# Row statistics counted in the layer that updates the rows, and constants loaded in a layer's beginning

**Profiler page.** The page is one execution under the profiler, slowest core; times in us unless marked ns, Lnnn a source line. Parts: engine busy times, 40 slices in busy tenths (PEclk is TensorE's granted clock), DMA queues, the critical chain, the costliest instruction groups (busy, mean ns, idle before and its releaser), DMA issues. The chain is left out here.

```text
span 2810.4 us, 97775 instructions
## 1 busy us (share of the span) xinstructions
PE 2415.3 (86%) x38790; PEld 1883.3 (67%) x38790; DVE 2202.5 (78%) x4938; ACT 1940.2 (69%) x4321; POOL 1633.4 (58%) x1710
## 2 busy tenths in 40 slices
PE   3999999999955999994969999999993888757997
PEld 2777777777733777772547787877772666655665
DVE  4899999999974999985346777787775888666775
ACT  2788888888846999981437777777773666445665
POOL 3777777777723455541007666666653777565665
PEclk9999999999976999997989999999996999858999
DMA  5222222222100000000012222222310000041111
GB/s 155 68 72 72 71 72 72 74 73 73 51 16 1 2 1 1 1 1 32 1 33 86 64 85 72 78 84 66 85 52 22 17 17 15 19 137 32 43 45 34
DMA packets 126748, 140.20 MB, mean 50 GB/s; under 512 B 17568, under 2 KB 115648, under 8 KB 125152
## 3 DMA queue, kind: packets, MB, share of 16 engines
q1 hardware_dynamic: 118448, 123.60, 14.9%
q0 software_dynamic: 3744, 10.31, 1.2%
q10 hardware_dynamic: 4112, 0.07, 0.1%
HBM read 123.78 MB, written 10.16 MB: 48 GB/s over the span
## 5 line engine op out<-in xcount | busy, mean ns | idle before, releaser
L2110 DVE TENSOR_TENSOR_SCAN m_s<-m_a,m_psBx 128x2048 f32<-128x2048 f32 x64 | 282.7, 4418 | 21.6 <-PE m_psBx L1885 18.7
L1397 DVE SCALAR_TENSOR_TENSOR ew_w<-x_psS,ew_w 128x1024 f16<-128x1024 f32 x128 | 156.3, 1221 | 135.5 <-ACT ew_w L1298 135.5
L676 ACT ACTIVATE x_prob<-x_prob,x_low 128x257 f32<-128x257 f32 x512 | 254.4, 512 | 4.6 <-DVE x_low L802 3.0
L1896 PE MATMUL m_psS<-m_s,all_ident 128*128 128x256 f32 x1024 | 237.8, 386 | 0.9 <-DVE m_s L2110 0.9
L1896 PEld LDWEIGHTS m_psS<-m_s,all_ident 128*128 128x128 f32 x1024 | 190.3, 191 | 43.1 <-issue 18.2
L802 DVE CUSTOM_DVE_ANT_0 x_prob<-x_psS,x_masked,x_prob 128x256 f32<-128x256 f32 x512 | 216.2, 478 | 1.8 <-PE x_psS L558 1.6
L2017 ACT ACTIVATE m_a<-m_dt,m_rate 128x248 f32<-128x248 f32 x512 | 205.8, 489 | 5.0 <-DVE m_s L2110 4.6
L691 ACT ACTIVATE x_kh<-x_psK,x_bk 128x256 f16<-128x256 f32 x256 | 107.5, 470 | 132.9 <-PE x_psK L442 132.9
L1118 PE MATMUL x_psV<-x_wvh,ew_w 128*128 128x256 f16 x1024 | 189.8, 274 | 0.2 <-issue 0.2
L1118 PE MATMUL x_psK<-ew_w,x_wkh 128*128 128x256 f16 x1024 | 176.7, 275 | 3.6 <-POOL ew_w L1071 3.0
L817 DVE SCALAR_TENSOR_TENSOR x_pTl<-x_psT,x_pTh 128x512 f16<-128x512 f32 x256 | 163.5, 679 | 0.5 <-ACT x_pTh L684 0.5
(11 more groups left out here) (539 smaller groups left out, 9009.1 us busy)
## 6 DMA issues: line engine op xcount, KB each, us to landing
x_ctx<-in_ctxT SPq DMA_DIRECT2D x64, 1024.0 KB, 7.0
x_mraw<-in_mask SPq DMA_DIRECT2D x128, 128.5 KB, 2.8
x_stage<-in_L_ffn_w SPq DMA_DIRECT2D x32, 256.0 KB, 3.7
e1r_stage<-in_L_ffn_w SPq DMA_DIRECT2D x8, 1024.0 KB, 5.1
all_xres<-in_x SPq DMA_DIRECT2D x1, 4096.0 KB, 14.5
ew_w<-x_vx SPq DMA_DIRECT2D x128, 32.0 KB, 5.7
e_x<-all_xres SPq DMA_DIRECT2D x32, 128.0 KB, 1.9
x_vxr<-x_vx SPq DMA_DIRECT2D x96, 8.0 KB, 2.3
```

The source lines that it names most:

```text
L676: act.activation(prob[c % 4][:, h, :], prob[c % 4][:, h, :], ACT.Exp, bias=low[c % 4][:, h:h + 1], scale=-1.0, accum_out=sm[c % 2][:, h:h ...
L1397: dve.scalar_tensor_tensor(pT[c % 4][1][:].rearrange("p r k n -> p (r k n)"), psS[c % 2][:], PS, pT[c % 4][0][:].rearrange("p r k n -> p ( ...
L1896: last = pe.matmul(psS[:, h * ST:(h + 1) * ST], con["ident"][:], S[h][:, :, m, :], start=m == 0, stop=m == NS - 1)
L2110: dve.tensor_tensor_scan(rows(S), rows(A), psBx[:], 0.0, ALU.mult, ALU.add).then_inc(scan_done, 1)
```

**Starting point.**

| | us |
|---|---|
| median of 3 runs (2813.34 to 2813.99) | 2813.55 |
| the profiled execution | 2812.27 |
| its span | 2810.4 |
| busy in the span: TensorE / VectorE / ScalarE / GpSimd | 2415.3 / 2202.5 / 1940.2 / 1633.4 |

**Task.**

```python
def _layernorm(x, axis=-1): ...   # (x - mean) / sqrt(var + eps) over the 256 features
x = x + _L0_xattn_ref(_layernorm(x), ctx_1024, ctx_1024, mask, ...)   # "x0": softmax cross attention
x = x + _L0_attn_ref(_layernorm(x), ...)      # "m0": state-space layer (conv, scan over 32 steps, gate)
x = x + _L0_ffn_ref(_layernorm(x), ...)       # "f0": feed-forward, 256 -> 1024 -> 256, second weights in 8 bits
x = x + _L1_xattn_ref(_layernorm(x), ctx_1024, ctx_1024, ...)         # "x1": sigmoid cross attention
x = x + _L1_attn_ref(_layernorm(x), ...)      # "a1": self attention with a position bias
x = x + _L1_ffn_ref(_layernorm(x), ...)       # "e1": 8 experts, one per row
```

**Modification.**

`begin_layer` no longer takes the statistics in four of its five uses. Instead, VectorE counts each tile in the layer that updates it, some steps after the update, into one buffer that lives through the program; `begin_layer` waits for the 32 counts and does the finish alone. In these four layers' beginnings ScalarE makes the high half straight from the loaded weights in one pass, and the low halves move from GpSimd to VectorE, behind the finish. Three layers hand `begin_layer` further work: the second cross attention and the feed-forward their constants' loads (with the feed-forward's rounding of its second weights), the state-space layer its constants' loads, the clearing of its two arrays and its decay rates. In the second cross attention's tail the split of one weight quarter moves between the counts.

```diff
-def begin_layer(nc, name, xres, norm, pairs):
-
+def begin_layer(nc, name, xres, norm, pairs, early=None):
+
+
+    counted, early = norm["counted"].get(name), early or {}
 
     with ExitStack() as ctx:
         sp = Space(nc, ctx, name)
         stage = [sp.sb(f"stage{n}", list(h.shape), F32) for n, (_, h, _, _) in enumerate(pairs)]
         landed = [sp.sem(f"landed{n}") for n in range(len(pairs))]
         scaled, hi_done, lo_done = sp.sem("scaled"), sp.sem("hi_done"), sp.sem("lo_done")
-        statistics = Statistics(sp)
+        statistics = Statistics(sp, norm["stats"])
         block = ctx.enter_context(nc.Block())
 
         @block.sync
         def _(sync):
             for n, (w, h, _, _) in enumerate(pairs):
                 sync.dma_start(stage[n][:], w.rearrange("(c p) o -> p c o", p=h.shape[0])).then_inc(landed[n], 16)
+            if "sync" in early:
+                early["sync"](sync)
 
         @block.scalar
         def _(act):
             for n, (_, h, _, scale) in enumerate(pairs):
                 act.wait_ge(landed[n], 16)
-                act.activation(stage[n][:], stage[n][:], ACT.Copy, scale=scale).then_inc(scaled, 1)
-                act.wait_ge(scaled, n + 1)
-                act.activation(h[:], stage[n][:], ACT.Copy).then_inc(hi_done, 1)
+                if counted:
+                    act.activation(h[:], stage[n][:], ACT.Copy, scale=scale).then_inc(hi_done, 1)
+                else:
+                    act.activation(stage[n][:], stage[n][:], ACT.Copy, scale=scale).then_inc(scaled, 1)
+                    act.wait_ge(scaled, n + 1)
+                    act.activation(h[:], stage[n][:], ACT.Copy).then_inc(hi_done, 1)
+            if "scalar" in early:
+                early["scalar"](act)
 
         @block.gpsimd
         def _(pool):
-            for n, (_, h, lo, _) in enumerate(pairs):
-                pool.wait_ge(hi_done, n + 1)
-                pool.tensor_tensor(lo[:], stage[n][:], h[:], ALU.subtract).then_inc(lo_done, 1)
-            pool.wait_ge(lo_done, len(pairs))
+            if not counted:
+                for n, (_, h, lo, _) in enumerate(pairs):
+                    pool.wait_ge(hi_done, n + 1)
+                    pool.tensor_tensor(lo[:], stage[n][:], h[:], ALU.subtract).then_inc(lo_done, 1)
+                pool.wait_ge(lo_done, len(pairs))
+            if "gpsimd" in early:
+                early["gpsimd"](pool)
 
         @block.vector
         def _(dve):
-            statistics(dve, xres, norm)
+            if not counted:
+                statistics(dve, xres, norm)
+            else:
+                dve.wait_ge(counted, NT)
+                statistics.finish(dve, norm)
+                for n, (_, h, lo, scale) in enumerate(pairs):
+                    dve.wait_ge(hi_done, n + 1)
+                    dve.scalar_tensor_tensor(lo[:], stage[n][:], scale, h[:], ALU.mult, ALU.subtract).then_inc(lo_done, 1)
+                dve.wait_ge(lo_done, len(pairs))
+            if "vector" in early:
+                early["vector"](dve)
+
+
+def count_rows(dve, xres, norm, layer, ready, n, g):
+
+    dve.wait_ge(ready, n)
+    dve.bn_stats(norm["stats"][:, g * 6:(g + 1) * 6], xres[:, g * D:(g + 1) * D]).then_inc(norm["counted"][layer], 1)
...
 # softmax_attention ("x0"), VectorE, in the loop and behind it
+                    if j == 0 and exists(i, c, -8):
+                        g = i * 2 + c // 4 - 2
+                        count_rows(dve, xres, norm, "m0w", x_done, g + 1, g)
...
+            count_rows(dve, xres, norm, "m0w", x_done, NT - 1, NT - 2)
             lo_ob(LASTI, 1)
             residual(LASTI, 1)
+            count_rows(dve, xres, norm, "m0w", x_done, NT, NT - 1)
...
 # sigmoid_attention ("x1")
+        def load_early(sync):
+            sync.dma_start(last32[:], d["ctxLast"]).then_inc(const_in, 16)
+            sync.dma_start(own_head[:], d["x1_own_head"]).then_inc(const_in, 16)
+            sync.dma_start(head_sum[:], d["x1_head_sum"]).then_inc(const_in, 16)
+            for g in range(2):
+                sync.dma_start(ctx32[g][:], d["ctxT"][g][:, :, :, 0:LAST]).then_inc(ctx_in[g], 16)
+
+        begin_layer(nc, "x1w", xres, norm, [(d[pre + "W" + k], *W[k], WS) for k in "qkvo"], {"sync": load_early})
...
-            load(0, 0)
-            load(0, 1)
...
             extract(LASTI, 4)
             extract(LASTI, 6)
+            count_rows(dve, xres, norm, "a1w", x_done, NT - 1, NT - 2)
+            lo_w(NT - 2)
             lo_ob(LASTI, 1)
             residual(LASTI, 1)
-            lo_w(NT - 2)
+            count_rows(dve, xres, norm, "a1w", x_done, NT, NT - 1)
             lo_w(NT - 1)
...
 # quantized_ffn ("f0")
-        begin_layer(nc, "f0w", xres, norm, [(d["L0_ffn_w1"], *W1, WS)])
...
+        def load_early(sync):
+            sync.dma_start(w2[:], d["L0_ffn_w2"].rearrange("(k p) o -> p k o", p=P)).then_inc(const_in, 16)
+            sync.dma_start(b1[:], d["L0_ffn_b1"]).then_inc(const_in, 16)
+            sync.dma_start(b2[:], d["L0_ffn_b2"].rearrange("(a n) -> a n", a=1).to_broadcast([P, D])).then_inc(const_in, 16)
+
+        def quantize_early(dve):
+            dve.wait_ge(const_in, 48)
+            dve.tensor_copy(w2q[:], w2[:], saturate=False).then_inc(wq_ready, 1)
+            dve.tensor_copy(b2q[:], b2[:]).then_inc(wq_ready, 1)
+
+        begin_layer(nc, "f0w", xres, norm, [(d["L0_ffn_w1"], *W1, WS)], {"sync": load_early, "vector": quantize_early})
...
-            dve.wait_ge(const_in, 48)
-            dve.tensor_copy(w2q[:], w2[:], saturate=False).then_inc(wq_ready, 1)
-            dve.tensor_copy(b2q[:], b2[:]).then_inc(wq_ready, 1)
...
+                        n = i * 8 + c - SPAN
                         residual(i, c)
+                        if n:
+                            count_rows(dve, xres, norm, "x1w", x_done, n, n - 1)
             run(dve, body)
             for c in range(8, 8 + SPAN):
+                n = LASTI * 8 + c - SPAN
                 residual(LASTI, c)
+                count_rows(dve, xres, norm, "x1w", x_done, n, n - 1)
+            count_rows(dve, xres, norm, "x1w", x_done, NT, NT - 1)
...
 # state_space ("m0")
+        def load_early(sync):
+            for t, k in ((conv_w, "conv_w"), (b_dt, "b_dt"), (d_par, "D_param"), (a_log, "A_log")):
+                sync.dma_start(t[:], d[pre + k]).then_inc(const_in, 16)
+            sync.dma_start(token[:], d["m0_token"]).then_inc(const_in, 16)
+
+        def clear_early(pool):
+            pool.memset(up[:], UP).then_inc(zeroed, 1)
+            for h in range(C):
+                pool.memset(A[h][:], 0.0).then_inc(zeroed, 1)
+
+        def rate_early(act):
+            act.wait_ge(const_in, 80)
+            act.activation(rate[:], a_log[:], ACT.Exp).then_inc(rate_exp, 1)
+
+        def negate_early(dve):
+            dve.wait_ge(rate_exp, 1)
+            dve.tensor_scalar(rate[:], rate[:], -1.0, None, ALU.mult).then_inc(rate_ready, 1)
+
+        begin_layer(nc, "m0w", xres, norm, [(d[pre + "W_in"], *Win, WS), (d[pre + "W_x"], *Wx, WS),
+                                       (d[pre + "W_dtC"], *WdC, WS), (d[pre + "W_out"], *Wout, WS)],
+                    {"sync": load_early, "gpsimd": clear_early, "scalar": rate_early, "vector": negate_early})
...
+            def count(n):
+                for t in range(2):
+                    count_rows(dve, xres, norm, "f0w", x_done, n + 1, 2 * n + t)
...
+                    if exists(i, c, -3):
+                        count(i * U + c - 3)
             run(dve, body)
+            count(NST - 3)
             read_out(LASTI, U - 1)
             gate(LASTI, U - 1)
+            count(NST - 2)
+            count(NST - 1)
...
 # program
+        norm["stats"] = sp.sb("stats", [P, NT * 6], F32)
+        norm["counted"] = {k: sp.sem(f"counted_{k}") for k in ("m0w", "f0w", "x1w", "a1w", "e1")}
```

More of the change, by code:

```diff
@@ L943, in sigmoid_attention @@
         W = {k: (sb(f"w{k}h", [P, C, D], F16), sb(f"w{k}l", [P, C, D], F16)) for k in "qkvo"}
-        begin_layer(nc, "x1w", xres, norm, [(d[pre + "W" + k], *W[k], WS) for k in "qkvo"])
+        ctx32 = [sb(f"ctx32_{n}", [P, GB, C, LAST], F32) for n in range(2)]
+        last32, own_head, head_sum = sb("last32", [P, C, NB], F32), sb("own_head", [64, D], F16), sb("head_sum", [P, C, 64], F32)
+        const_in, ctx_in = sem("const_in"), [sem(f"ctx_in{n}") for n in range(2)]
+        def load_early(sync):
[5 more added lines that the diff above has]
+        begin_layer(nc, "x1w", xres, norm, [(d[pre + "W" + k], *W[k], WS) for k in "qkvo"], {"sync": load_early})
         def parts(name, shape, turns):
             return [(sb(f"{name}h{n}", shape, F16), sb(f"{name}l{n}", shape, F16)) for n in range(turns)]
-        ctx32 = [sb(f"ctx32_{n}", [P, GB, C, LAST], F32) for n in range(2)]
         lent = Lent(experts_w)
         ctxp = lent({"j": GB, "c": C, "s": LAST}, 2, "p (j c s) -> p j c s")
-        last32 = sb("last32", [P, C, NB], F32)
         (lastp,) = parts("last", [P, C, NB], 1)
```

(26 more changed lines are left out.)

**Estimate beforehand.** It took one serial chain at the four handovers, where TensorE idles, to set the time: 2813.5 us less 41 us at the entries plus 14 us of counting in the layers gave 2786.5 us, 8 times in 10 between 2775 and 2797.

**After the run.** Faster: a run takes 1.5% less time than it did.

The changed kernel takes 2770.84 us (median of 4 runs, 2769.54 to 2771.40), against 2813.45 us before (median of 4). The ratio is 0.9849, with a 95% interval of 0.9832 to 0.9866: 42.6 us less. The profiled execution has a span of 2769.0 us, 41.4 us under that of before.

What follows compares the result with a forecast made beforehand.

Steps and rivals of the forecast that it cites:

- one serial chain at each entry: At the four layer handovers, with TensorE idle: row statistics, finish, new block, constants' transfers, first normalised tile; 41 us gained together.
- a longer tail of the feed-forward: End of the feed-forward layer: the counts lengthen VectorE's chain, losing 1.5 us before the second cross attention's entry.
- the feed-forward's second weights for the transfer that landed last: Feed-forward entry: 1 MB landing only at 1321.5 now comes with the first weights; normalisation starts near 1311, not 1323: 12 us.
- The memsets at the state-space entry: State-space entry: two memsets, 6.96 us together, now run beside the finish and may slow it; gain 12 us, between 10 and 15.
- The counting inside the layers: In every layer, counting costs about 0.35 us for each of 31 tiles; 14 us come back together.
- almost no room: First cross attention: VectorE busy 720 of 756 us beside TensorE's 726, so 9 of 11 us of counting charged.
- 4 us to the state-space layer: State-space layer: VectorE busy 376 of 450 us and often waiting for TensorE; counting charged at 4 us.
- 1 us to the second cross attention: Second cross attention layer: VectorE busy 482 of 626 us; counting charged at 1 us.

**Why the prediction was wrong.**

**The main cause of the outcome.** The kernel became 42.6 us faster because the four entries, in which TensorE waits, shrank from 94.6 to 52.2 us together, while the layers gave almost nothing back: without them the kernel takes 1.0 us more. The prediction said 2786 us, between 2775 and 2797; the kernel takes 2770.8 us. The direction was right, and the range was missed.

**The entries: the size right, the chain incomplete.** The prediction had one serial chain at each entry (statistics, finish, new block, transfers, first tile) and 41 us of gain, after 1.5 us for a longer tail of the feed-forward. Measured to TensorE's first matmul it is 10.3, 12.7, 10.9 and 8.4 us, where the prediction had 12, 12, 9.5 and 7.5. But there was a second chain beside the statistics, the weights' (load, two passes of ScalarE, GpSimd's low half), which ended only 6.1, 3.9, 7.7 and 5.0 us ahead of them. The prediction did not weigh it. Its sum came out because the change shortens that chain too; in that much it was luck. It also took the feed-forward's second weights for the transfer that landed last; in the trace the rounding waited for that of a bias, sent behind them.

**The memsets at the state-space entry: right mechanism, at the low end.** They were said to slow the finish in place of the first normalisation, for 12 us between 10 and 15. Two operations of 0.18 us took 1.29 and 3.45 us there, and 10.3 us were left up to the first matmul (7.7 us up to the start of the first normalisation, which the memsets no longer slow down). With the run of statistics put back ahead of the finish, so that the memsets were over before it, the same two operations took 0.18 us each.

**The counting inside the layers: the step that failed.** The prediction took VectorE's busy time for work: "almost no room" in 720 of 756 us, so 9 of 11 us of counting charged to the first cross attention, 4 us to the state-space layer, 1 us to the second cross attention, 14 us in all. Measured are -2.7, +1.8 and -1.3 us. In the first cross attention alone this is 11.7 us of the 15.2 us by which the kernel undercut the forecast. Some of VectorE's busy time there was waiting, inside an instruction. A masking operation of 128x1028 lasted 1.57 us because it ended 0.54 us after a GpSimd operation that ran beside it; its shortest time in the same trace is 0.69 us. A count ahead of it, 0.43 us, is swallowed by that wait: masking became 1.11 us, and VectorE's busy time in the layer stayed at 727 us with 31 operations more.

That this is the cause was shown by place and by number. Only the counts of the first cross attention were moved ahead of or behind the masking operation, or made twice. The start of the layer's last update:

| counts of each tile, place | masking, us in the layer | last update starts, us |
|---|---|---|
| none (kernel of before; changed kernel with the run of 32 statistics back) | 48.5 (of before) | 810.6; 810.1 |
| one, ahead (the changed kernel, twice; kernel of before with only the counting) | 35.4 (changed) | 807.9; 808.5; 809.0 |
| two, ahead | 25.7 | 806.9 |
| one, behind | 49.5 | 818.6 |
| two, behind | 48.5 | 828.3 |

Behind the masking a count costs its time: 10.7 us for one and 20.4 us for two against the changed kernel, 8.0 and 17.7 us against the kernel of before, which has none. The prediction had charged 9 us, so the price was right for a place behind the masking. There VectorE sets the layer's time: TensorE's waits for VectorE's row maxima were 1.1 us in the changed kernel, 7.6 us with one count behind and 17.7 us with two. Ahead of it the first is free and so is the second. What failed is the step from a busy engine to a full price for any work added to it, wherever it stands.

The state-space layer's 4 us were charged too high as well. Its +1.8 us is of one pair of traces; it took 460.5 to 462.3 us in the six traces with counts and 460.4 and 460.5 us in the two without. In the second cross attention (640.7 to 645.1 us with counts, 641.2 and 643.8 us without) no cost can be seen.

The Trainium skill's page "SBUF — State Buffer", section "Who interferes with whom", has the rule: VectorE and GpSimd share one pair of ports as an exclusive lock; a `tensor_scalar` or `copy` that uses both ports holds it, and whoever comes second "fully blocks". The traces agree: every masking beside the first of GpSimd's two operations, in all eight traces, ended 0.54 to 0.56 us after it, and by the same rule the two small finish operations ended with the memsets. The rule would also have GpSimd blocked behind masking: its second operation of the pair has a recorded time of 2.34 or 2.35 us wherever a masking came between, against 1.89 or 1.90 us in the first two groups, where none did, which agrees, as far as GpSimd's spans can be trusted.

**What the two parts of the change are worth.** The kernel of before with only the counting took 22.4 us less, although it leaves out four runs of 10.6 us: the second chain of each entry ended only 3.9 to 7.7 us earlier, and then the constants' loads followed. The changed kernel with the runs of statistics back and no counts, so that only the moves are left, took 12.6 us less than the kernel of before. Both parts gave 42.6 us, 7.6 us more than their sum in whole runs and 15 us more in the entries themselves. The 7.6 us are the weaker figure: each of the three differences has an interval of some 5 us to either side. In the traced executions the spans are 17.9, 8.3 and 41.4 us shorter, again 15 us more than the sum.

**Open.** That the first cross attention is 1 to 4 us shorter with counts ahead of the masking than with none was seen in all four such traces; why was not tried. The feed-forward's layer took 128.2 to 129.9 us with counts and 127.7 and 127.9 us without, so 0.3 to 2.2 us more, of which the prediction had 1.5 us in its tail; what sets them was not taken apart.

**What to carry to other kernels.**

A busy engine is not a full one: where an operation of one shape has very different times in one trace (here 0.69 and 1.57 us), look at what the other engine does when it ends, for new work put ahead of it may cost nothing while the same work behind it costs its whole length. Here the new work was not itself held up: a row statistic kept its 0.43 us beside GpSimd's operation. At a point where all engines meet, list the chain of every engine with its end: taking the longest away gives only the distance to the next one, and two changes that each shorten one chain are to be judged together. Clearing of memory that is moved beside a critical chain should be checked for what it holds up there.

**What the runs showed of the hardware that was not expected.**

- A VectorE instruction's recorded time contains its wait for GpSimd, with no idle time shown: 1.57, 1.11 and 0.78 us for the same masking of 128x1028 with none, one or two operations of 0.43 us ahead of it. A row statistic placed beside the same GpSimd operation kept its 0.43 us.
- Beside memsets of 128x4096 on GpSimd, a copy and a `tensor_scalar` of only 128x32 took 1.29 and 3.45 us instead of 0.18 us each, while 31 aggregations of statistics beside the first memset took their usual 2.15 us together.
- Two orders of the same instructions in VectorE's loop body, two counts ahead of the masking or behind it, differ by 21.4 us over 30 groups.
